# x in one tile of 128 pixels a frame for each pair of units, in place of a ring of four units

## The chip, the cores and the metric

The kernel runs on one core of a Trainium2 chip (one NeuronCore). The metric is the time of one execution on the device in microseconds; the median of several executions counts.

## What is computed

x has 128 frames of 1024 channels and 14 x 14 pixels, in clips of T = 8 frames. All arithmetic is float32.

```python
y = einsum('nchw,oc->nohw', x, w1) + b1                  # 1024 -> 512 channels
z = y as (clip, pixel, channel, time)
d = dwconv_t(z, wb1) + dwconv_t(z, wb2) + dwconv_t(z, wb3) + dwconv_t(z, wb4)   # 1, 3, 5, 7 taps over the 8 frames
out = x + einsum('nihw,oi->nohw', d, w2) + b2            # 512 -> 1024 channels
```

The four convolutions along time act on each of the 512 channels by itself and are summed, so they are one of 7 taps.

## The kernel before, in words

**Tiling.** A unit is 64 neighbouring pixels (SPAN) of all 8 frames of a clip, 512 columns. The pixels of all 16 clips are counted through (16 x 196 = 3136), so there are 49 units, and a unit that holds the end of a clip has two pieces (`pieces`, L41). Channels lie on the 128 partitions in blocks: 8 blocks of x and of the result (KB), 4 of y (MB). A block of a unit is 128 x 512 numbers, 256 KB.

**Pairs.** Unit 0 goes by itself. The other 48 make 24 pairs, a(p) = 2p + 1 and b(p) = 2p + 2 (L205 to L209). The first matrix product of a pair is done by Strassen's scheme (in Winograd's form): the four quarters B11, B21 (unit a, channel halves 0 and 1) and B12, B22 (unit b) enter 7 products in place of 8. Each float32 product is three products of rounded halves (hi*hi, hi*lo, lo*hi). ScalarE rounds an operand to `q_hi` (L462), VectorE subtracts to give `q_lo` (L726); there are two operand buffers, so an operand may be split while the one before is used.

**TensorE's order in pair p (L411 to L432):** A11_B11 (x of unit a, half 0), A12_B21 (unit a, half 1), the second matrix product `conv2` of the unit a(p-1), S3_T3, conv2 of b(p-1), S2_T2, A22_T4, S1_T1, S4_B22. A product is 24 matmuls of 512 columns, a conv2 96. In each product k = 0 and k = 2 of four wait for the two halves of `q_lo` (L331, L332). The sums T2, T3, T4 are made by VectorE from x of both units (`sum_t`, L736).

**Results.** `conv2` adds to a PSUM bank that ScalarE has seeded with x + b2 (`seed`, L548). `take_out` (L556) copies a finished block over x of the same block in its tile, and then seeds a later one. So x of a unit lives until its results are stored.

**The ring.** `xs` (L92) has room for RING = 4 units. Unit u is in place u % 4. The place 3 holds the raw w1 until all its parts are split and summed (`raw`, L121), so unit 3 is loaded after that (L276 to L281).

**SyncE's queue (L236 to L303)** issues all loads and stores of x, in one order written out by hand. Start: w1 and unit 0 in turns, unit 1, two quarters of w2, unit 2, two quarters of w2, then unit 3 behind the waits for w1. After that, for each unit u: `store(u, j)` for the four quarters j (two blocks each, each behind the block's `o_read`), and then for each quarter a wait for its stores to land and the load of unit u + 4 (L283 to L289):

```python
            for u in range(UNITS - 1):
                for j in range(KB // 2):
                    store(u, j)
                if u + RING < UNITS:
                    for j in range(KB // 2):
                        sp.wait_ge(out_stored[u % RING][j], 16 * moved(u))
                        load(u + RING, j)
```

A DMA moves one block, or one piece of one: for each of 128 channels and 8 frames a run of 64 pixels (256 bytes), or of a piece's pixels.

**Who waits for x:** ScalarE's `split_x` (L464) and the seeds in `take_out` (L564), VectorE's `sum_t` for unit b (L742, L743), all for semaphores of a quarter of a unit, `x_loaded`. ScalarE's order of work in a pair stands in L601 to L691, VectorE's in L830 to L953.

Of the kernel before, what the change touches and what calls it, by code (L numbers as in the profile page):

```python
# [5 lines left out]
P = 128  # L6


def bottleneck_kernel(nc, x, w1, w2, small, small_sizes, out):
# [14 lines left out]
    RING = 4  # L24
# [28 lines left out]

    def loaded(u):

        return sum(2 * len(pieces(v)) for v in range(u % RING, u + 1, RING) if v > 0)
# [28 lines left out]
    with ctx:  # L85
# [6 lines left out]
        xs = sb("xs", [P, RING, KB, T, SPAN])  # L92
# [28 lines left out]
        raw = xs[:, 3, :, :, :].rearrange("p k t s -> p (k t s)").rearrange("p (k m o) -> p k m o", k=KB, m=MB)  # L121
# [18 lines left out]
        x_loaded = [[sem(f"x_loaded{r}_{j}") for j in range(KB // 2)] for r in range(RING)]  # L140
        out_stored = [[sem(f"out_stored{r}_{j}") for j in range(KB // 2)] for r in range(RING)]
# [54 lines left out]
        def x_of(u, k0, k1):  # L196
            return xs[:, u % RING, k0:k1, :, :].rearrange("p k t s -> p k (t s)")
# [38 lines left out]
        def _(sp):  # L236
            def load(u, j):
                for k in (2 * j, 2 * j + 1):
                    for clip, s, n, to in pieces(u):
                        sp.dma_start(xs[:, u % RING, k, :, to:to + n],  # L240
                                     x_v[clip, :, :, k, s:s + n]).then_inc(x_loaded[u % RING][j], 16)

            def store_block(u, k):
                sp.wait_ge(o_read, KB * u + k + 1)
                for clip, s, n, of in pieces(u):
                    sp.dma_start(out_v[clip, :, :, k, s:s + n],
                                 xs[:, u % RING, k, :, of:of + n]).then_inc(out_stored[u % RING][k // 2], 16)
# [13 lines left out]
            (clip, s, n, to), = pieces(0)  # L261
            for k in range(KB):
                load_w1(k)
                sp.dma_start(xs[:, 0, k, :, to:to + n], x_v[clip, :, :, k, s:s + n]).then_inc(x0_loaded[k], 16)
# [28 lines left out]
            (clip, s, n, of), = pieces(u)  # L293
            for h in range(2):
# [3 lines left out]
                             xs[:, u % RING, KB - 1, t, of:of + n]).then_inc(last_stored, 16)  # L298
            for u in range(UNITS - RING, UNITS):
                for j in range(KB // 2):  # L300
                    short = u == UNITS - 1 and j == KB // 2 - 1
                    sp.wait_ge(out_stored[u % RING][j], 16 * (moved(u) - (1 if short else 0)))
# [135 lines left out]
        def _(act):  # L438
# [21 lines left out]
            def split_b(n, h, raw):  # L460
                act.wait_ge(*used[n - 2])
                nc.scalar.activation(q_hi[:, n % 2, half(h), :], raw, ACT.Copy).then_inc(b_hi_ready, 1)  # L462

            def split_x(n, u, kh, h):  # L464
                act.wait_ge(x_loaded[u % RING][(KB // 4) * kh + h], 16 * loaded(u))
                split_b(n, h, x_half(u, kh, h))

            def split_t(p, i, h):
                act.wait_ge(t_ready, 8 * p + 2 * (i - S3_T3) + h + 1)
                split_b(operand_of(p, i), h, yd[:, T_AT[h], :, :])  # L470
# [77 lines left out]
            def seed(u, k):  # L548
# [4 lines left out]
                nc.scalar.activation(o_ps[k % OB][:, 0:COLS], x_of(u, k, k + 1)[:, 0, :], ACT.Identity,  # L553
                                     bias=b2_t[:, k:k + 1]).then_inc(o_seeded, 1)

            def take_out(u, k):  # L556
                act.wait_ge(o_done, KB * u + k + 1)
                nc.scalar.activation(x_of(u, k, k + 1)[:, 0, :], o_ps[k % OB][:, 0:COLS], ACT.Copy).then_inc(o_read, 1)  # L558
# [4 lines left out]
                if v < UNITS:  # L563
                    act.wait_ge(x_loaded[v % RING][n // 2], 16 * loaded(v))  # L564
# [134 lines left out]
            x_last = x_of(UNITS - 1, KB - 1, KB)[:, 0, :]  # L699
            for k in range(KB - 1):  # L700
                take_out(b(PAIRS - 1), k)
                if k == OB:
                    act.wait_ge(o_read, KB * (UNITS - 1) + k + 1)
                    nc.scalar.activation(last_ps[1][:, COLS // 2:COLS], x_last[:, COLS // 2:COLS], ACT.Identity,
                                         bias=b2_t[:, KB - 1:KB]).then_inc(last_seeded, 1)
            for h in range(2):
                act.wait_ge(last_done, h + 1)
                cols = slice(h * COLS // 2, (h + 1) * COLS // 2)
                nc.scalar.activation(x_last[:, cols], last_ps[h][:, cols], ACT.Copy).then_inc(last_read, 1)

        @block.vector
        def _(dve):
# [5 lines left out]
            def split_x0(k):  # L718
                dve.wait_ge(x0_hi_ready, k + 1)
                nc.vector.tensor_tensor(q_lo[:, k // KH, k % KH, :], x_of(0, k, k + 1)[:, 0, :],  # L720
                                        q_hi[:, k // KH, k % KH, :].bitcast(f32),
                                        ALU.subtract).then_inc(x0_lo_ready, 1)

            def split_b(n, g, h, raw):
                dve.wait_ge(b_hi_ready, 2 * g + h + 1)
                nc.vector.tensor_tensor(q_lo[:, n % 2, half(h), :], raw, q_hi[:, n % 2, half(h), :].bitcast(f32),  # L726
                                        ALU.subtract).then_inc(b_lo_ready, 1)
# [296 lines left out]
```

## Time and profile before

| | us |
|---|---|
| median of 3 runs | 2016.72 (2016.53 to 2017.17) |
| the profiled execution, its own time | 2017.59 |
| its span, first to last instruction | 2015.8 |
| TensorE busy | 2008.6 |
| VectorE busy | 1501.5 |
| ScalarE busy | 1211.1 |
| the x and result queue, share of 16 DMA engines | 92.1% |

The profile is one execution, taken by the hardware. Times are microseconds unless marked ns. Engines: PE is TensorE's matmuls, PEld its weight loads, DVE VectorE, ACT ScalarE, POOL GpSimd, SP SyncE; a q behind a name is the engine's sequencer, which waits and issues DMAs. L12 is line 12 of the kernel. "Idle" is time of an engine before an instruction, with the instruction or DMA whose end ended it. PEclk is the share of TensorE's clock that was granted. The mean duration of a matmul (389 ns) is longer than the distance of two starts, since matmuls are pipelined.

### The profile page before, as it was taken

The numbers are of one execution on the slowest core, as the hardware profiler recorded it, in microseconds if no ns is written. First come the engines' busy times: TensorE is split into PE (matmuls) and PEld (weight loads), VectorE is DVE, ScalarE is ACT, GpSimd is POOL, SyncE is SP. The second block draws the span as 40 slices with busy tenths as digits, with TensorE's granted clock in tenths as the row PEclk, the third lists the DMA queues.
The fourth block names the chain that finished last, engine by engine and source line by source line (L and its number), as shares of the span: only waits on it lengthen the run. The fifth ranks groups of instructions, "written<-read, shape, count | busy, mean of one in ns | idle before, by whom it ended". The sixth has DMA issues, their size and how long they took to land.

```text
span 2015.8 us, 24293 instructions
## 1 busy us (share of the span) xinstructions
PE 2008.6 (100%) x8854; PEld 1659.0 (82%) x8854; DVE 1501.5 (74%) x2124; ACT 1211.1 (60%) x1739; POOL 2.3 (0%) x11
## 2 busy tenths in 40 slices
PE   9999999999999999999999999999999999999999
PEld 7878888888888888888888888888888888888887
DVE  7978686686776866868768678686686876867864
ACT  6665665666556556566566655665666556565565
POOL 0000000000000000000000000000000000000000
PEclk9999999999999999999999999999999999999999
DMA  9878969969699798998899998988969779598686
GB/s 210 108 123 83 127 85 108 122 71 137 86 98 129 62 128 97 95 141 63 112 102 103 125 87 101 98 114 103 107 91 98 135 83 114 88 117 117 78 63 84
DMA packets 1069592, 211.39 MB, mean 105 GB/s; under 512 B 1065376, under 2 KB 1069472, under 8 KB 1069472
## 3 DMA queue, kind: packets, MB, share of 16 engines
q1 hardware_dynamic: 1069328, 209.78, 92.1%
q8 instruction: 70, 1.15, 0.3%
q14 instruction: 50, 0.41, 0.1%
q10 hardware_dynamic: 144, 0.05, 0.0%
HBM read 107.00 MB, written 102.76 MB: 104 GB/s over the span
## 4 chain that ended last, share of the span: by engine, by line
PE 97%; DVE 2%; DMA 0%; ACT 0%; issue 0%; SPq 0%; DVEq 0%; ACTq 0%
PE o_ps L355 17%; PE o_ps L357 17%; PE o_ps L356 17%; PE w_ps L338 8%; PE w_ps L339 8%; PE w_ps L340 8%; PE z_ps L339 6%; PE z_ps L338 6%; PE z_ps L340 6%; DVE yd L786 1%; PE o_ps L394 0%; PE o_ps L397 0%; PE o_ps L400 0%; DVE q_lo L726 0%; DMA xs<-x_dram 0%; DVE yd L759 0%
## 5 line engine op out<-in xcount | busy, mean ns | idle before, releaser
L786 DVE SCALAR_TENSOR_TENSOR yd<-yd,params 128x448 f32<-128x448 f32 (+2 forms) x1176 | 644.1, 611 | 0.0
L355 PE MATMUL o_ps<-q_hi,w_hi 128*128 128x512 f32 x1564 | 608.6, 389 | 0.7 <-ACT o_ps L553 0.6
L356 PE MATMUL o_ps<-q_lo,w_hi 128*128 128x512 f32 x1564 | 608.4, 389 | 0.0
L357 PE MATMUL o_ps<-q_hi,w_lo 128*128 128x512 f32 x1564 | 608.4, 389 | 0.0
L726 DVE TENSOR_TENSOR q_lo<-yd,q_hi 128x1024 fp32r<-128x1024 f32 x192 | 232.5, 1222 | 317.3 <-ACT q_hi L462 317.3
L558 ACT ACTIVATE xs<-o_ps 128x512 f32<-128x512 f32 x391 | 229.4, 587 | 219.2 <-PE o_ps L357 217.3
L462 ACT ACTIVATE q_hi<-yd 128x1024 fp32r<-128x1024 f32 x192 | 200.0, 1054 | 257.2 <-DVE yd L753 175.6
L355 PEld LDWEIGHTS o_ps<-q_hi,w_hi 128*128 128x128 f32 x1564 | 293.5, 188 | 62.4 <-ACT o_ps L553 1.0
L357 PEld LDWEIGHTS o_ps<-q_hi,w_lo 128*128 128x128 f32 x1564 | 293.5, 188 | 61.0
L356 PEld LDWEIGHTS o_ps<-q_lo,w_hi 128*128 128x128 f32 x1564 | 293.5, 188 | 60.9
L338 PE MATMUL w_ps<-q_hi,wc_hi 128*128 128x512 f32 x768 | 298.9, 389 | 0.7 <-DVE q_lo L726 0.7
L340 PE MATMUL w_ps<-q_hi,wc_lo 128*128 128x512 f32 x768 | 298.8, 389 | 0.0
L339 PE MATMUL w_ps<-q_lo,wc_hi 128*128 128x512 f32 x768 | 298.8, 389 | 0.0
L553 ACT ACTIVATE o_ps<-xs,params 128x512 f32<-128x512 f32 x392 | 271.4, 693 | 37.1 <-ACT xs L558 1.5
L726 DVE TENSOR_TENSOR q_lo<-xs,q_hi 128x1024 fp32r<-128x1024 f32 x144 | 175.6, 1220 | 78.9 <-ACT q_hi L462 78.6
L338 PE MATMUL z_ps<-q_hi,wc_hi 128*128 128x512 f32 x576 | 224.1, 389 | 0.0
L339 PE MATMUL z_ps<-q_lo,wc_hi 128*128 128x512 f32 x576 | 224.1, 389 | 0.0
L340 PE MATMUL z_ps<-q_hi,wc_lo 128*128 128x512 f32 x576 | 224.1, 389 | 0.0
L462 ACT ACTIVATE q_hi<-xs 128x1024 fp32r<-128x1024 f32 x144 | 144.7, 1052 | 103.2 <-PE w_ps L340 63.5
L792 DVE TENSOR_TENSOR q_lo<-yd,q_hi 128x512 fp32r<-128x512 f32 x196 | 124.4, 686 | 78.0 <-ACT q_hi L546 78.0
L338 PEld LDWEIGHTS w_ps<-q_hi,wc_hi 128*128 128x128 f32 x768 | 144.1, 188 | 31.0 <-DVE q_lo L726 1.1
L340 PEld LDWEIGHTS w_ps<-q_hi,wc_lo 128*128 128x128 f32 x768 | 144.1, 188 | 29.9
(54 smaller groups left out, 1331.2 us busy)
## 6 DMA issues: line engine op xcount, KB each, us to landing
xs<-x_dram SPq DMA_DIRECT2D x272, 256.0 KB, 5.2
out_dram<-xs SPq DMA_DIRECT2D x271, 256.0 KB, 6.4
xs<-x_dram SPq DMA_DIRECT2D x16, 240.0 KB, 3.9
out_dram<-xs SPq DMA_DIRECT2D x16, 240.0 KB, 6.0
xs<-x_dram SPq DMA_DIRECT2D x16, 224.0 KB, 4.3
out_dram<-xs SPq DMA_DIRECT2D x16, 224.0 KB, 7.9
xs<-x_dram SPq DMA_DIRECT2D x16, 208.0 KB, 4.1
out_dram<-xs SPq DMA_DIRECT2D x16, 208.0 KB, 6.6
```

The costliest lines, as they stand in the source:

```text
L338: nc.tensor.matmul(o, hi, qh, start=(k == 0 and starts), stop=False, skip_group_check=adds)
L339: nc.tensor.matmul(o, hi, ql, start=False, stop=False, skip_group_check=adds)
L340: last = nc.tensor.matmul(o, lo, qh, start=False, stop=(k == KH - 1), skip_group_check=adds)
L355: nc.tensor.matmul(o, hi, q_hi[:, n % 2, j, :], start=False, stop=False, skip_group_check=True)
L356: nc.tensor.matmul(o, hi, q_lo[:, n % 2, j, :], start=False, stop=False, skip_group_check=True)
L357: last = nc.tensor.matmul(o, lo, q_hi[:, n % 2, j, :], start=False, stop=(j == MB - 1), skip_group_check=True)
L462: nc.scalar.activation(q_hi[:, n % 2, half(h), :], raw, ACT.Copy).then_inc(b_hi_ready, 1)
L553: nc.scalar.activation(o_ps[k % OB][:, 0:COLS], x_of(u, k, k + 1)[:, 0, :], ACT.Identity, bias=b2_t[:, k:k + 1]).then_inc(o_seeded, 1)
L558: nc.scalar.activation(x_of(u, k, k + 1)[:, 0, :], o_ps[k % OB][:, 0:COLS], ACT.Copy).then_inc(o_read, 1)
L726: nc.vector.tensor_tensor(q_lo[:, n % 2, half(h), :], raw, q_hi[:, n % 2, half(h), :].bitcast(f32), ALU.subtract).then_inc(b_lo_ready, 1)
L786: nc.vector.scalar_tensor_tensor(d, yd[:, y_of(p, q), c, of], taps[:, m, tap:tap + 1], d, ALU.mult, ALU.add).then_inc(sides_done[q], 1)
L792: nc.vector.tensor_tensor(q_lo[:, n % 2, m, :], yd[:, place_of(u, m), m % MH, :], q_hi[:, n % 2, m, :].bitcast(f32), ALU.subtract).then_in ...
```

## The change

`xs` becomes two tiles, one for the even and one for the odd pairs, each with 128 neighbouring pixels a frame: unit a in the first 64, unit b in the others. A pair is loaded at once, with one DMA for a block of both units: runs of 128 pixels (512 bytes), or two pieces where the 128 pixels hold the end of a clip. A quarter of pair p + 2 is loaded when that quarter is stored of both a(p) and b(p), and the loads are issued in between b(p)'s stores, one quarter behind them. Unit 0 has a place of its own, `x0`, in the first half of the odd pairs' tile, and the raw w1 lies in its second half; so of pair 1 the quarters 2 and 3 are loaded after w1 is done with, and the quarters 0 and 1 after unit 0 is stored. In the start pair 0 is loaded ahead of all of w2. Reads and writes of x by ScalarE and VectorE go frame by frame (64 elements in a row, then a step of 128), by `x_block` and `by_frames`; their counts and sizes are the same. The diff's core (left out: renamed arguments, the same `by_frames` edit at the other uses of x):

```diff
...
-    def pieces(u):
-        found, at, end = [], u * SPAN, (u + 1) * SPAN
+    def pieces(at, n=SPAN):
+        found, to, end = [], 0, at + n
         while at < end:
-            n = min(end - at, HW - at % HW)
-            found.append((at // HW, at % HW, n, at - u * SPAN))
-            at += n
+            m = min(end - at, HW - at % HW)
+            found.append((at // HW, at % HW, m, to))
+            at, to = at + m, to + m
         return found
-    def moved(u):
-        return sum(2 * len(pieces(v)) for v in range(u % RING, u + 1, RING))
-    def loaded(u):
-        return sum(2 * len(pieces(v)) for v in range(u % RING, u + 1, RING) if v > 0)
+    def pieces_of(u):
+        return pieces(u * SPAN)
+    def pieces_of_pair(p):
+        return pieces((2 * p + 1) * SPAN, 2 * SPAN)
+    def loaded(p):
+        return sum(2 * len(pieces_of_pair(v)) for v in range(p % 2, p + 1, 2))
+    def stored(u):
+        return sum(2 * len(pieces_of(v)) for v in range((u - 1) % 4 + 1, u + 1, 4)) if u else 2
...
-        xs = sb("xs", [P, RING, KB, T, SPAN])
+        xs = [None, None]
+        xs[0] = sb("xs0", [P, KB, T, 2 * SPAN])
+        x1_at = nc.sbuf_base
+        xs[1] = sb("xs1", [P, KB, T, 2 * SPAN])
+        x0 = nc.alloc_sbuf_tensor_at("x0", [P, KB, T, SPAN], f32, offset=x1_at)
+        raw = nc.alloc_sbuf_tensor_at("raw", [P, KB, MB, P], f32, offset=x1_at + 4 * KB * COLS)
...
-        raw = xs[:, 3, :, :, :].rearrange("p k t s -> p (k t s)").rearrange("p (k m o) -> p k m o", k=KB, m=MB)
...
         def x_of(u, k0, k1):
-            return xs[:, u % RING, k0:k1, :, :].rearrange("p k t s -> p k (t s)")
+            if u == 0:
+                return x0[:, k0:k1, :, :]
+            side_of = SPAN * ((u - 1) % 2)
+            return xs[(u - 1) // 2 % 2][:, k0:k1, :, side_of:side_of + SPAN]
+        def x_block(u, k):
+            return x_of(u, k, k + 1)[:, 0, :, :]
+        def by_frames(v):
+            if len(v.shape) == 2:
+                return v.rearrange("p (t s) -> p t s", s=SPAN)
+            return v.rearrange("p k (t s) -> p k t s", s=SPAN)
+        def store_of(u):
+            return out_stored[(u - 1) % 4] if u else out0_stored
...
-            def load(u, j):
+            def load(p, j):
                 for k in (2 * j, 2 * j + 1):
-                    for clip, s, n, to in pieces(u):
-                        sp.dma_start(xs[:, u % RING, k, :, to:to + n],
-                                     x_v[clip, :, :, k, s:s + n]).then_inc(x_loaded[u % RING][j], 16)
+                    for clip, s, n, to in pieces_of_pair(p):
+                        sp.dma_start(xs[p % 2][:, k, :, to:to + n],
+                                     x_v[clip, :, :, k, s:s + n]).then_inc(x_loaded[p % 2][j], 16)
             def store_block(u, k):
                 sp.wait_ge(o_read, KB * u + k + 1)
-                for clip, s, n, of in pieces(u):
+                for clip, s, n, of in pieces_of(u):
                     sp.dma_start(out_v[clip, :, :, k, s:s + n],
-                                 xs[:, u % RING, k, :, of:of + n]).then_inc(out_stored[u % RING][k // 2], 16)
+                                 x_block(u, k)[:, :, of:of + n]).then_inc(store_of(u)[k // 2], 16)
             def store(u, j):
                 for k in (2 * j, 2 * j + 1):
                     store_block(u, k)
+            def load_again(p, j):
+                for u in (a(p - 2), b(p - 2)):
+                    sp.wait_ge(store_of(u)[j], 16 * stored(u))
+                load(p, j)
...
             for j in range(KB // 2):
-                load(1, j)
-            load_w2(0)
-            load_w2(1)
-            for j in (0, 2, 1, 3):
-                load(2, j)
-            load_w2(2)
-            load_w2(3)
+                load(0, j)
+            for j in range(KB // 2):
+                load_w2(j)
             sp.wait_ge(w1_lo_ready, len(PARTS))
             sp.wait_ge(s_ready[2], 1)
             sp.wait_ge(s_ready[4], 1)
             sp.wait_ge(s_lo_ready[S3_T3], 1)
+            for j in range(KB // 4, KB // 2):
+                load(1, j)
             for j in range(KB // 2):
-                load(3, j)
-            for u in range(UNITS - 1):
+                store(0, j)
+            for j in range(KB // 4):
+                for h in (2 * j, 2 * j + 1):
+                    sp.wait_ge(store_of(0)[h], 16 * stored(0))
+                load(1, j)
+            for p in range(PAIRS):
                 for j in range(KB // 2):
-                    store(u, j)
-                if u + RING < UNITS:
-                    for j in range(KB // 2):
-                        sp.wait_ge(out_stored[u % RING][j], 16 * moved(u))
-                        load(u + RING, j)
+                    store(a(p), j)
+                if p == PAIRS - 1:
+                    break
+                for j in range(KB // 2):
+                    store(b(p), j)
+                    if j > 0 and p + 2 < PAIRS:
+                        load_again(p + 2, j - 1)
+                if p + 2 < PAIRS:
+                    load_again(p + 2, KB // 2 - 1)
...
             def split_x0(k):
                 act.wait_ge(x0_loaded[k], 16)
-                nc.scalar.activation(q_hi[:, k // KH, k % KH, :], x_of(0, k, k + 1)[:, 0, :],
+                nc.scalar.activation(by_frames(q_hi[:, k // KH, k % KH, :]), x_block(0, k),
                                      ACT.Copy).then_inc(x0_hi_ready, 1)
...
             def split_b(n, h, raw):
                 act.wait_ge(*used[n - 2])
-                nc.scalar.activation(q_hi[:, n % 2, half(h), :], raw, ACT.Copy).then_inc(b_hi_ready, 1)
+                nc.scalar.activation(by_frames(q_hi[:, n % 2, half(h), :]), raw, ACT.Copy).then_inc(b_hi_ready, 1)
             def split_x(n, u, kh, h):
-                act.wait_ge(x_loaded[u % RING][(KB // 4) * kh + h], 16 * loaded(u))
+                p = (u - 1) // 2
+                act.wait_ge(x_loaded[p % 2][(KB // 4) * kh + h], 16 * loaded(p))
                 split_b(n, h, x_half(u, kh, h))
...
             def take_out(u, k):
                 act.wait_ge(o_done, KB * u + k + 1)
-                nc.scalar.activation(x_of(u, k, k + 1)[:, 0, :], o_ps[k % OB][:, 0:COLS], ACT.Copy).then_inc(o_read, 1)
+                nc.scalar.activation(x_block(u, k), by_frames(o_ps[k % OB][:, 0:COLS]), ACT.Copy).then_inc(o_read, 1)
...
```

## Rows read from the trace of the kernel before

**Rows 1.** The page: span, busy time by engine, the chain that ended last

```profile
span 2015.8 us, 24293 instructions
...
PE 2008.6 (100%) x8854; PEld 1659.0 (82%) x8854; DVE 1501.5 (74%) x2124; ACT 1211.1 (60%) x1739; POOL 2.3 (0%) x11
...
PE 97%; DVE 2%; DMA 0%; ACT 0%; issue 0%; SPq 0%; DVEq 0%; ACTq 0%
```

**Rows 2.** Waits: who waited for whom, us in total, times, longest us

```profile
ACT q_hi L447 <- DMA xs<-x_dram: 5.8, 8, 1.5
```

**Rows 3.** DMA queues of the page: packets, MB, share of 16 engines

```profile
q1 hardware_dynamic: 1069328, 209.78, 92.1%
```

**Rows 4.** Timeline of SyncE, 1000 to 1110 us: start us, us, what

```profile
1025.03 16.51 SPq L240 DMA_DIRECT2D xs<-x_dram  x16
1041.59 29.73 SPq L246 DMA_DIRECT2D out_dram<-xs  x16
```

**Rows 5.** Timelines of ScalarE and TensorE around a pair's start, same columns

```profile
983.26 2.01 ACT L462 ACTIVATE q_hi<-xs 128x1024 fp32r<-128x1024 f32 x2 [1.67 <-PE z_ps L340]
...
988.44 0.39 PE L338 MATMUL z_ps<-q_hi,wc_hi 128*128 128x512 f32 x1
...
995.24 0.39 PE L338 MATMUL w_ps<-q_hi,wc_hi 128*128 128x512 f32 x1
...
1030.65 0.58 ACT L558 ACTIVATE xs<-o_ps 128x512 f32<-128x512 f32 x1
...
1070.04 0.39 PE L338 MATMUL z_ps<-q_hi,wc_hi 128*128 128x512 f32 x1
```

**Rows 6.** Busy time in stretches of cut second units' stores; last columns: PEclk, DMA share, GB/s

```profile
313.00:338.00 25.00, 25.00 (x112) 20.71 (x111) 18.19 (x20) 16.65 (x21) 0.00 (x0) 1.00 1.34 82
...
1048.00:1079.00 31.00, 31.00 (x138) 25.66 (x138) 24.80 (x32) 19.74 (x25) 0.00 (x0) 1.00 1.35 66
```

**Rows 7.** The same view: uncut stores, cut loads, uncut loads

```profile
969.00:981.00 12.00, 12.00 (x55) 9.94 (x54) 8.80 (x10) 7.22 (x10) 0.00 (x0) 1.00 1.41 117
1033.00:1044.00 11.00, 11.00 (x51) 9.09 (x50) 5.24 (x7) 7.08 (x12) 0.00 (x0) 1.00 1.03 148
1082.00:1088.00 6.00, 6.00 (x28) 4.95 (x28) 6.00 (x12) 2.11 (x4) 0.00 (x0) 1.00 1.08 223
```

**Rows 8.** The tile view of the results, 917 to 947 us (unit 21)

```profile
L246 SPq DMA_DIRECT2D out_dram<-xs x16: 372/583/2127, 921.3 to 945.1; - x16
...
DMA to landing us min/median/max: 3.4/7.0/10.2
```

**Rows 9.** Timeline of VectorE, 978 to 1006 us: start us, us, what

```profile
984.35 1.22 DVE L726 TENSOR_TENSOR q_lo<-xs,q_hi 128x1024 fp32r<-128x1024 f32 x1 [0.69 <-ACT q_hi L462]
```

**Rows 10.** Timelines of ScalarE, SyncE, TensorE at the start; landing of stores issued until 87.0

```profile
33.80 1.05 ACT L457 ACTIVATE w_hi<-w_raw 128x1024 fp32r<-128x1024 f32 x1
...
60.84 14.32 SPq L240 DMA_DIRECT2D xs<-x_dram  x16
75.20 13.10 SPq L246 DMA_DIRECT2D out_dram<-xs  x8
...
66.45 0.58 ACT L558 ACTIVATE xs<-o_ps 128x512 f32<-128x512 f32 x1
...
88.98 0.39 PE L338 MATMUL z_ps<-q_hi,wc_hi 128*128 128x512 f32 x1
...
DMA to landing us min/median/max: 9.4/9.8/10.2
```

**Rows 11.** Timeline of the warm-up matmuls, and stretches at the end (PEclk before DMA share)

```profile
1.31 4.20 PE L408 MATMUL o_ps<-zeros 128*128 128x512 bf16 x10 [1.31 <-POOL zeros L307]
...
2012.00:2014.00 2.00, 0.00 (x0) 0.00 (x0) 0.00 (x0) 0.30 (x1) 0.00 (x0) 1.00 1.09 100
2015.00:2015.80 0.80, 0.00 (x0) 0.00 (x0) 0.00 (x0) 0.00 (x0) 0.00 (x0) 0.86 0.00 0
```

**Rows 12.** The tile view of xs on SyncE, the load issued at 1025.03

```profile
DMA to landing us min/median/max: 6.0/6.0/6.0
```

More of the change, by code:

```diff
@@ L23, in bottleneck_kernel @@
     UNITS = CLIPS * HW // SPAN
-    RING = 4
     PAIRS = (UNITS - 1) // 2
@@ L139, in bottleneck_kernel @@
         params_loaded = sem("params_loaded")
-        x_loaded = [[sem(f"x_loaded{r}_{j}") for j in range(KB // 2)] for r in range(RING)]
-        out_stored = [[sem(f"out_stored{r}_{j}") for j in range(KB // 2)] for r in range(RING)]
+        x_loaded = [[sem(f"x_loaded{r}_{j}") for j in range(KB // 2)] for r in range(2)]
+        out0_stored = [sem(f"out0_stored{j}") for j in range(KB // 2)]
+        out_stored = [[sem(f"out_stored{r}_{j}") for j in range(KB // 2)] for r in range(4)]
         pool_step = sem("pool_step")
@@ L259, in load_w2 @@
                              w2[:, :, 2 * j:2 * j + 2, :]).then_inc(w2_loaded[j], 16)
-            (clip, s, n, to), = pieces(0)
+            (clip, s, n, to), = pieces_of(0)
             for k in range(KB):
                 load_w1(k)
-                sp.dma_start(xs[:, 0, k, :, to:to + n], x_v[clip, :, :, k, s:s + n]).then_inc(x0_loaded[k], 16)
+                sp.dma_start(x0[:, k, :, to:to + n], x_v[clip, :, :, k, s:s + n]).then_inc(x0_loaded[k], 16)
             for n in range(KB, len(PARTS)):
@@ L292, in _ @@
                 store_block(u, k)
-            (clip, s, n, of), = pieces(u)
+            (clip, s, n, of), = pieces_of(u)
             for h in range(2):
@@ L297, in _ @@
                 sp.dma_start(out_v[clip, :, t, KB - 1, s:s + n],
-                             xs[:, u % RING, KB - 1, t, of:of + n]).then_inc(last_stored, 16)
-            for u in range(UNITS - RING, UNITS):
+                             x_block(u, KB - 1)[:, t, of:of + n]).then_inc(last_stored, 16)
+            for u in range(UNITS - 4, UNITS):
                 for j in range(KB // 2):
                     short = u == UNITS - 1 and j == KB // 2 - 1
-                    sp.wait_ge(out_stored[u % RING][j], 16 * (moved(u) - (1 if short else 0)))
+                    sp.wait_ge(store_of(u)[j], 16 * (stored(u) - (1 if short else 0)))
             sp.wait_ge(last_stored, 32)
@@ L563, in take_out @@
                 if v < UNITS:
-                    act.wait_ge(x_loaded[v % RING][n // 2], 16 * loaded(v))
+                    p = (v - 1) // 2
+                    act.wait_ge(x_loaded[p % 2][n // 2], 16 * loaded(p))
                     act.wait_ge(o_read, KB * u + k + 1)
@@ L698, in _ @@
             take_out(a(PAIRS - 1), KB - 1)
-            x_last = x_of(UNITS - 1, KB - 1, KB)[:, 0, :]
+            x_last = x_block(UNITS - 1, KB - 1)
             for k in range(KB - 1):
@@ L708, in _ @@
                 cols = slice(h * COLS // 2, (h + 1) * COLS // 2)
-                nc.scalar.activation(x_last[:, cols], last_ps[h][:, cols], ACT.Copy).then_inc(last_read, 1)
+                t = slice(h * T // 2, (h + 1) * T // 2)
+                nc.scalar.activation(x_last[:, t, :], by_frames(last_ps[h][:, cols]), ACT.Copy).then_inc(last_read, 1)
         @block.vector
@@ L725, in split_b @@
                 dve.wait_ge(b_hi_ready, 2 * g + h + 1)
-                nc.vector.tensor_tensor(q_lo[:, n % 2, half(h), :], raw, q_hi[:, n % 2, half(h), :].bitcast(f32),
-                                        ALU.subtract).then_inc(b_lo_ready, 1)
+                nc.vector.tensor_tensor(by_frames(q_lo[:, n % 2, half(h), :]), raw,
+                                        by_frames(q_hi[:, n % 2, half(h), :]).bitcast(f32), ALU.subtract).then_inc(b_lo_ready, 1)
             def split_x(p, i, h):
@@ L733, in split_t @@
             def split_t(p, i, h):
-                split_b(operand_of(p, i), b_of(p, i), h, yd[:, T_AT[h], :, :])
+                split_b(operand_of(p, i), b_of(p, i), h, by_frames(yd[:, T_AT[h], :, :]))
             def sum_t(p, i, h):
@@ L739, in sum_t @@
                 b12, b22 = x_half(b(p), 0, h), x_half(b(p), 1, h)
-                t = yd[:, T_AT[h], :, :]
+                t = by_frames(yd[:, T_AT[h], :, :])
                 if i == S3_T3:
-                    dve.wait_ge(x_loaded[b(p) % RING][h], 16 * loaded(b(p)))
-                    dve.wait_ge(x_loaded[b(p) % RING][KB // 4 + h], 16 * loaded(b(p)))
+                    dve.wait_ge(x_loaded[p % 2][h], 16 * loaded(p))
+                    dve.wait_ge(x_loaded[p % 2][KB // 4 + h], 16 * loaded(p))
                     if h == 0:
```

10 lines of the change are left out of this document (5 added, 5 removed).

## The prediction

> **What bounds the kernel now.** I read the shares and the chain of waits first. TensorE works 2008.6 of 2015.8 us (8854 matmuls, 0.227 us each) and 97% of the chain is its own matmuls [rows 1]. So no other engine and no transfer sets the time today: faster loads can win nothing but the 7 us in which TensorE rests, and those lie at the two ends. The waits show no wait of the steady state for a DMA; the one named belongs to the first eight blocks [rows 2]. The question is only whether the change makes x late.
>
> Then the queue. All x and all results go through one queue, whose packets take 92.1% of 16 engines' time [rows 3], in runs of 64 pixels (256 bytes) and less. In one pair period (pair 12) SyncE issues the 16 loads of unit 27 for 16.5 us and right behind them the 16 stores of unit 24 for 29.7 us [rows 4]. Today x of the first unit of a pair is loaded as soon as the first old unit is stored, and only the second unit's waits for the second. Unit 27 is issued from 1025 to 1041.5 and its first product starts at 1070 [rows 4, 5], some 30 us ahead. This distance is what the change spends.
>
> **The price of a transfer.** A unit that crosses a clip's end is cut in two, so its 8 blocks are 16 DMAs of 128 KB on average, with as many rows (1024) each as an uncut block has. In stretches that hold little but stores of a cut second unit the queue moves 82, 77, 69, 66, 68, 69 and 82 GB/s (seven rows of one kind; the first and the slowest stand in [rows 6]); 131.1 KB by these is s = 1.60, 1.70, 1.90, 1.99, 1.93, 1.90 and 1.60 us a DMA. These are all seven such units (6, 12, 18, 24, 30, 36, 42). Uncut stores: 117 GB/s, 262.1 KB, 2.24 us. Uncut loads: 223 GB/s, 1.18 us. Cut loads: 148 GB/s, 0.89 us for 131.1 KB [rows 7]. So a store is priced by its rows rather than its bytes, a load by both.
>
> **Part 1, the loads.** Before, 48 units need 504 load DMAs (33 uncut, 15 cut). After, 24 pairs need 312 (9 uncut, 15 cut). A cut pair moves 4.19 MB in 16 DMAs of 262.1 KB, rows of 256 bytes on average. I take l = 1.18 us, the uncut load of today, which has the same mean row. Bounds: 0.89 us (size counts for nothing), and 1.48 us (two cut loads and one more uncut one per block of 512 KB, halved). The queue's work falls, but TensorE doesn't wait for it today, so this saving is worth nothing.
>
> **Part 2, the wait moves, in the steady state.** Count from T, the start of a pair's first product on TensorE (988.44 for pair 12); the next T is 81.6 us later (1070.04) [rows 5]. The first result block of the second old unit is ready at T + 42.8 (1030.65 + 0.58) [rows 5]; a store lands at the earliest 3.4 us after its issue [rows 8]. The new order on SyncE is: store blocks 0-1, store 2-3, wait for 0-1 to land, load quarter 0, store 4-5, wait, load quarter 1, store 6-7, wait, load quarter 2, wait for 6-7, load quarter 3. For a cut second unit the queue never runs dry in that list (16 stores at 1.9 us outlast results that come every 2.7 us), so the last quarter lands at T + 42.8 + 3.4 + 15 s + 16 l.
>
> When is it needed? The split of a half takes 2.3 us from ScalarE's start to VectorE's end (983.26 to 984.35 + 1.22), and the fourth quarter's product part starts on TensorE 6.8 us after the next T (995.24 against 988.44) [rows 5, 9]. So the four quarters have to be there at next T - 2.3, - 0.9, + 3.1 and + 4.5; the last one is T + 86.1. The stall of TensorE is 15 s + 16 l - 39.9 = 15 s - 21.0: 3.0, 4.5, 7.5, 8.9, 8.0, 7.5 and 3.0 us. The seven sum to 42.4 us. Nothing hides it: one product more or less is all that ScalarE and VectorE run ahead, as only two operand buffers exist.
>
> It happens in each third pair (2, 5, 8, ... 20), since such a pair's successor by two starts 60 pixels further in the clip and is cut as well. The others: neither unit cut, T + 42.8 + 3.4 + 7 x 2.24 + 16 x 1.18 = T + 80.8, 5 us early. First unit cut: its stores land until 945.1 + 10.2 = 955.3, that is T + 48.5 in that period (its T is 988.44 - 81.6 = 906.8) [rows 8]; then 8 stores and 8 uncut loads of 512 KB at no more than 2.36 us give T + 85.3, 1 us early at worst. I count both as nothing.
>
> **Part 3, the start.** Unit 0 and w1 now lie where pair 1's x will. Quarters 2 and 3 of pair 1 are issued from 60.8, as unit 3 is now; half of its 14.3 us of issues puts the first store at 68.0. All results of unit 0 are there by then (the last one's copy starts at 66.45 [rows 10]). Today those 8 stores take from 75.20 to 87.0 + 10.2 = 97.2, that is 22.0 us [rows 10]; so the last lands at 90.0 and quarters 0 and 1 (8 DMAs, the second behind all eight stores) at 99.4. They are needed at 88.98 - 0.9 = 88.1, 88.98 being the T of pair 1 [rows 10]. Stall: 11.3 us (9.0 with l = 0.89, 13.7 with 1.48). The load of pair 0 goes ahead of w2: its 8 DMAs of 512 KB cost 8 x 1.18 = 9.4 us more ahead of the first w2 quarter if bytes count in full, and none if rows do. Today the split of that quarter begins at 33.80, 55 us before pair 1 and one product before the conv2 that reads it [rows 10]; that product, 24 x 0.227 = 5.4 us, covers the middle of the two: 0, bounds 0 and 5.
>
> **Part 4, the clock.** The granted clock is still full from 2012 to 2014, where TensorE has no matmul left, and is 0.86 of full on average from 2015.0 to 2015.8, so it fell to the lower of its two levels, 1.2 from 2.4 GHz, after over 3 us of rest. The ten warm-up matmuls took 4.2 us, 0.42 each, against 0.23 for the same 512 columns later [rows 1, 11]. Taking the same loss of 0.19 x 10 = 1.9 us for each rest of over 3.5 us, and such rests in the start and in the four longest stalls: 10 us. Bounds 0 and 16.
>
> **Part 5, the access shapes.** Reads and writes of x by frames stay the same counts of elements. They are under other work: VectorE, the busier of the two engines that touch x, is at 74% [rows 1, 2]. Price 0; if a frame's edge cost time, that cover would first have to go.
>
> **Sum.** 42.4 + 11.3 + 0 + 10 = 64 us on the profiled execution's 2017.6 (its span 2015.8 and 1.8 around it); its median of runs is 2016.7, 0.9 less, so 2081. With all low ends: 15 s - 25.6 gives 0, 0, 2.9, 4.3, 3.4, 2.9, 0 = 13.5, with 9.0 at the start and no clock 22.5: 2039. With all high ends: 42.4 + 7 x 4.8 + 13.7 + 5 + 16 = 111: 2128.
>
> **Rivals.** (a) *Loads run beside stores* instead of behind them. Then the last quarter lands four loads after the last store, 15 s + 4 l - 39.9, below zero for all seven, and only the start stays: 90.0 + 4.7 - 88.1 = 6.6, with the clock 8.5: 2025, still slower. For it: with stores alone the engines' packets take 1.34 and 1.35 of the engines' time [rows 6], so packets overlap. Against it: the load issued at 1025.03 while a store was under way landed after 6.0 us, though a store of an empty queue lands in 3.4 [rows 8, 12]. The Trainium skill, DMA: Bandwidth & Descriptors, section "Two DMAs through the same engine are not ordered", says that descriptors of one queue start in order but are pipelined, with the engine's read and write sides as separate queues; by that rule the sum would lean to 2025, and the 6.0 us speak against it.
>
> (b) *Not slower.* The place is the last wait for a store ahead of quarter 3. It decides when 15 s + 16 l falls under 39.9 for every unit (s of 1.35 with l of 1.18 does it), and at the start when the eight stores land by 83 instead of 90. That takes stores a third cheaper than in any stretch shown, for instance if today's loads between them are what slows them. TensorE then stays at its own 2008.6: 2017, perhaps 2 to 3 less or more.
>
> (c) *Uncut pairs are late too*, if rows of 512 bytes load at over 2.4 us a DMA: eight more stalls of some 5 us on top of the high end, 2160.
>
> (d) *The change does less than it says*: if SyncE's waits cost nothing because every store has landed anyway, that is (b).
>
> **How the numbers follow.** Chances: forecast 0.78, (a) 0.11, (b) 0.08, (c) 0.03. The predicted time is the forecast's 2081. Its own range, 2039 to 2128, is narrowed a little at the top, where all terms would have to be high together, and drawn down to take in part of (a): 2028 to 2120. 0.2% of the time, 4 us, is what a measurement can tell here. Slower: the forecast, (a) and (c), less a remainder of (a) with a start that fits: 0.90. Same 0.08. Faster 0.02, since only a few us of rest exist.
>
> **What would show it.** Waits of ScalarE's split (line 462's successor) for the DMA of xs: one at the start of some 11 us, then seven of 3 to 9 us, in pairs 4, 7, ... 22, 245 us apart, by far the longest in the middle, in the quarters 2 and 3 and not in 0 and 1. The granted clock under full speed behind the longest. The queue's share well under 92%, with 312 loads. Wrong would be: no such waits (a or b); waits in every pair (c); stalls with another releaser, a VectorE or ScalarE line (part 5).

## The result, and the profile after

| | before | after |
|---|---|---|
| median of runs, us | 2016.78 (2016.53 to 2017.17) | 2058.36 (2055.86 to 2061.31) |
| the profiled execution, its own time | 2017.59 | 2058.47 |
| its span | 2015.8 | 2056.7 |

The ratio is 1.0206, with a 95% interval of 1.0195 to 1.0218: 41.6 us slower. The forecast was 2081, in a range of 2028 to 2120, so the time lies inside the range, 23 us below the single number.

The page of the profile after, the lines that answer to [rows 1, 3]:

```profile
span 2056.7 us, 24191 instructions
...
PE 2019.2 (98%) x8854; PEld 1661.2 (81%) x8854; DVE 1502.6 (73%) x2124; ACT 1212.1 (59%) x1739; POOL 2.1 (0%) x11
...
q1 hardware_dynamic: 869648, 209.77, 67.0%
...
PE 80%; SPq 11%; DVE 4%; DMA 3%; ACT 1%; issue 1%; DVEq 0%; ACTq 0%
```

The queue does less than before (870 thousand packets for 1069 thousand, 67.0% for 92.1%), and the kernel is slower: the queue's share bounded nothing. The chain that ended last now runs through SyncE and DMAs, 14% together, where 97% of it was TensorE. VectorE and ScalarE are as busy as before, to about 1 us, and the pairs that wait for no load still take 81.60 us; so the access by frames costs nothing. The waits, us in all, times, longest:

```profile
ACT q_hi L500 <- DMA xs<-x_dram: 64.3, 21, 11.0
...
PE w_ps L376 <- DVE q_lo L767: 20.0, 12, 2.9
...
PE z_ps L376 <- ACT yd L520: 10.8, 1, 10.8
```

L500 is the split of x on ScalarE (L462 before). It waits for x itself, which it never did after the start [rows 2].

**The start.** Timelines of SyncE, ScalarE and TensorE:

```profile
62.44 8.06 SPq L266 DMA_DIRECT2D xs<-x_dram  x8
70.54 12.07 SPq L272 DMA_DIRECT2D out_dram<-x  x8
82.72 12.44 SPq L266 DMA_DIRECT2D xs<-x_dram  x8
...
95.32 1.06 ACT L500 ACTIVATE q_hi<-xs 128x1024 fp32r<-128x1024 f32 x1 [11.03 <-DMA xs<-x_dram]
99.47 1.06 ACT L500 ACTIVATE q_hi<-xs 128x1024 fp32r<-128x1024 f32 x1 [3.10 <-DMA xs<-x_dram]
100.44 1.25 ACT L520 ACTIVATE yd<-z_ps,params 128x512 f32<-128x512 f32 x2
...
101.16 0.80 PE L376 MATMUL z_ps<-q_hi,wc_hi 128*128 128x512 f32 x1 [10.79 <-ACT yd L520]
```

The second load quarter is there at 99.47 (forecast 99.4), and pair 1 starts at 101.16 where it was 88.98 [rows 10]. The last row names something that the forecast had not: TensorE waits for L520, `begin`, which empties the PSUM bank z_ps of the product before it in that bank. It needs no x at all. It stands behind the two splits in ScalarE's order, so it waits with them.

One smaller delay lies ahead of this one. Pair 0 is now loaded with unit 2 in the same DMAs, so its fourth quarter comes later: ScalarE waits for it, and TensorE for ScalarE and VectorE. Neither wait was there before.

```profile
34.26 1.06 ACT L500 ACTIVATE q_hi<-xs 128x1024 fp32r<-128x1024 f32 x1 [1.48 <-DMA xs<-x_dram]
...
36.63 0.50 PE L376 MATMUL w_ps<-q_hi,wc_hi 128*128 128x512 f32 x1 [0.72 <-DVE q_lo L767]
```

Pair 0's third product starts at 63.01 where it was 61.78. In this kernel it costs nothing, since pair 1 waits much longer for its own x, but it comes back in experiment 7.

**A late pair in the steady state**, pair 10, which takes the place of the cut unit 18. SyncE, ScalarE, TensorE:

```profile
807.01 8.85 SPq L272 DMA_DIRECT2D out_dram<-xs  x8
816.99 6.62 SPq L266 DMA_DIRECT2D xs<-x_dram  x4
823.65 4.47 SPq L272 DMA_DIRECT2D out_dram<-xs  x4
828.22 7.15 SPq L266 DMA_DIRECT2D xs<-x_dram  x4
835.42 4.99 SPq L272 DMA_DIRECT2D out_dram<-xs  x4
840.50 11.04 SPq L266 DMA_DIRECT2D xs<-x_dram  x8
...
851.26 1.06 ACT L500 ACTIVATE q_hi<-xs 128x1024 fp32r<-128x1024 f32 x1 [5.33 <-DMA xs<-x_dram]
855.69 1.06 ACT L500 ACTIVATE q_hi<-xs 128x1024 fp32r<-128x1024 f32 x1 [3.37 <-DMA xs<-x_dram]
...
846.06 0.39 PE L376 MATMUL z_ps<-q_hi,wc_hi 128*128 128x512 f32 x1
...
853.72 0.47 PE L376 MATMUL w_ps<-q_hi,wc_hi 128*128 128x512 f32 x1 [2.06 <-DVE q_lo L767]
...
858.06 0.80 PE L376 MATMUL w_ps<-q_hi,wc_hi 128*128 128x512 f32 x1 [2.52 <-DVE q_lo L767]
...
934.74 0.39 PE L376 MATMUL z_ps<-q_hi,wc_hi 128*128 128x512 f32 x1
```

Read TensorE's rows first: pair 10 takes from 846.06 to 934.74, 88.7 us instead of 81.6. Its second product stops twice for VectorE's low part, which waits for ScalarE's split, which waits for the load. The last quarter is there at T + 9.6 (855.69 - 846.06), and was allowed T + 4.5. SyncE's rows show the interleaved order: from 807.01 on it has something to issue until 851.5, so this is a queue with work in it all the time, not a queue at rest behind a semaphore.

The starts of all pairs, read from TensorE's rows in the same way, give where the time went. Before, each pair from 2 on took 81.60.

| longer by, us | start | pair 1 | 4 | 7 | 10 | 13 | 16 | 19 | 22 | all others |
|---|---|---|---|---|---|---|---|---|---|---|
| forecast (without the clock) | 11.3 | - | 3.0 | 4.5 | 7.5 | 8.9 | 8.0 | 7.5 | 3.0 | 0 |
| measured | 12.2 | 1.8 | 2.4 | 4.5 | 7.1 | 5.1 | 3.9 | 3.8 | 0.8 | 0.0 |

**The clock.** Stretches of half clock, busy time of TensorE second (PEclk is the third number from the end):

```profile
93.81:104.05 10.24, 2.89 (x7) 2.34 (x8) 5.32 (x8) 5.63 (x8) 0.00 (x0) 0.50 0.52 101
854.98:861.81 6.83, 4.31 (x11) 2.98 (x10) 5.03 (x9) 3.51 (x5) 0.00 (x0) 0.50 0.00 0
1605.91:1609.32 3.41, 3.41 (x9) 2.64 (x8) 3.41 (x7) 0.60 (x2) 0.00 (x0) 0.50 0.00 0
sum 20.48, PE 10.62 PEld 7.96 DVE 13.76 ACT 9.75 POOL 0.00; mean PE 3.54 PEld 2.65 DVE 4.59 ACT 3.25 POOL 0.00
```

Three times TensorE ran at 1.2 of 2.4 GHz, each time in or behind a stall: at pair 1's start, in pair 10 and in pair 19. Of 10.6 busy us at half speed, half at most is loss: 5 us, within the figures of the table above. Most of pair 1's 1.8 us is this: its first product took 6.9 us (101.16 to 108.08) where a product takes 5.4.

### The profile page after: what moved, and what is told of

It reads as the page before. It is cut to its first block, busy times and chain, and to the rows that moved or that the text cites. A ratio compares the mean times of both kernels' runs of the same rounds, so it can differ in the third digit from the quotient of the medians.

```text
span 2056.7 us, 24191 instructions
## 1 busy us (share of the span) xinstructions
PE 2019.2 (98%) x8854; PEld 1661.2 (81%) x8854; DVE 1502.6 (73%) x2124; ACT 1212.1 (59%) x1739; POOL 2.1 (0%) x11
## 4 chain that ended last, share of the span: by engine, by line
PE 80%; SPq 11%; DVE 4%; DMA 3%; ACT 1%; issue 1%; DVEq 0%; ACTq 0%
PE o_ps L393 16%; PE o_ps L395 16%; PE o_ps L394 16%; SPq L266 7%; PE w_ps L376 6%; PE w_ps L378 6%; PE w_ps L377 6%; PE z_ps L376 4%; PE z_ps L378 4%; PE z_ps L377 4%; SPq L272 3%; DVE yd L827 2%; DMA xs<-x_dram 2%; DVE q_lo L767 1%; ACT q_hi L500 1%
## 5 line engine op out<-in xcount | busy, mean ns | idle before, releaser
L500 ACT ACTIVATE q_hi<-yd 128x1024 fp32r<-128x1024 f32 x192 | 200.2, 1055 | 256.9 <-DVE yd L794 175.4
L597 ACT ACTIVATE xs<-o_ps 128x512 f32<-128x512 f32 x383 | 225.0, 587 | 193.4 <-PE o_ps L395 191.1
L592 ACT ACTIVATE o_ps<-xs,params 128x512 f32<-128x512 f32 x384 | 266.5, 694 | 36.7 <-ACT xs L597 1.5
L500 ACT ACTIVATE q_hi<-xs 128x1024 fp32r<-128x1024 f32 x144 | 146.3, 1055 | 162.8 <-DMA xs<-x_dram 64.3
```

Of the source, the lines that this page charges most:

```text
L500: nc.scalar.activation(by_frames(q_hi[:, n % 2, half(h), :]), raw, ACT.Copy).then_inc(b_hi_ready, 1)
L592: nc.scalar.activation(by_frames(o_ps[k % OB][:, 0:COLS]), x_block(u, k), ACT.Identity, bias=b2_t[:, k:k + 1]).then_inc(o_seeded, 1)
L597: nc.scalar.activation(x_block(u, k), by_frames(o_ps[k % OB][:, 0:COLS]), ACT.Copy).then_inc(o_read, 1)
```

## The experiments

All kernels below were made from the changed one. They ran in three sets, each with the kernel before beside it: set 1 (experiments 1 to 4, before 2017.44 us), set 2 (5 and 6, 2017.76) and set 3 (7 and a repeat of the change, 2017.16). Which set a kernel is from turned out to matter.

**1. Give each unit its own wait back.** The tile, its layout and the start stay. The rows of the loads are 64 pixels again; experiment 3 shows that narrow rows alone make the change slower, so a gain here is not theirs.

```diff
                 for j in range(KB // 2):
                     store(a(p), j)
+                load_unit_again(a(p + 2))
...
                 for j in range(KB // 2):
                     store(b(p), j)
-                    if j > 0 and p + 2 < PAIRS:
-                        load_again(p + 2, j - 1)
+                load_unit_again(b(p + 2))
```

> The tile of 128 pixels, the frame-wise access and the start stay; from pair 2 on x is loaded unit by unit again, each unit right behind the stores of the unit four before it, with rows of 64 pixels. If the wait for both old units makes the cost (mine), the seven steady stalls of the profile after (2.4, 4.4, 7.1, 5.1, 3.9, 3.8, 0.8 us by the distance of two pairs' starts, 27 us in all) go and only the start's 12.2 and the 1.8 behind it stay: 2031 (2028 to 2036). If the tile's layout or the access by frames cost anything, the time stays near 2058, with stalls that end on VectorE or ScalarE in every pair.

2033.4 us (ratio 1.0080, 1.0065 to 1.0095). No pair from 2 on is longer than 81.60, and the split of x waits four times in the whole kernel, all at the start:

```profile
ACT q_hi L529 <- DMA xs<-x_dram: 19.2, 4, 12.2
```

So the wait for the second unit makes the steady stalls, and the tile with its access by frames costs nothing.

**2. No cut units.** The kernel reads and writes other pixels than it should and leaves some unwritten; its transfers have the same bytes in whole blocks.

```diff
     def pieces_of(u):
-        return pieces(u * SPAN)
+        if u == UNITS - 1:
+            return pieces(HW - SPAN)
+        return pieces(u // 3 * HW + u % 3 * SPAN)
...
     def pieces_of_pair(p):
-        return pieces((2 * p + 1) * SPAN, 2 * SPAN)
+        at = (2 * p + 1) * SPAN
+        return pieces(at - max(0, at % HW + 2 * SPAN - HW), 2 * SPAN)
```

> The change with other places: units are stored at pixels 0, 64 and 128 of a clip and pairs loaded from a place in one clip, so no DMA is cut; it reads and writes other pixels than the reference's, and leaves some unwritten. Loads and stores move the same bytes in 8 DMAs a unit or pair. If stores of a cut second unit (16 DMAs of 1.5 to 1.8 us) are what makes a pair late (mine), no steady stall is left and the start loses about 10: 2029 (2025 to 2034). If the wait for both units' stores makes each pair late by itself, stalls stay in pairs without cuts: over 2045.

2029.2 us (1.0057, 1.0041 to 1.0074), with no steady stall. The wait for both units stands in every pair here, and costs nothing by itself; it does where the second unit's stores are 16 DMAs. This edit makes the loads whole as well, but cut loads alone are not enough: in the change pairs 5, 8, ... 20 have them, behind a second unit that is not cut, and lose nothing.

**3. Narrow rows in the loads.**

```diff
     def pieces_of_pair(p):
-        return pieces((2 * p + 1) * SPAN, 2 * SPAN)
+        later = [(clip, s, n, SPAN + to) for clip, s, n, to in pieces((2 * p + 2) * SPAN)]
+        return pieces((2 * p + 1) * SPAN) + later
```

> The change as it is, its waits and its order, but each pair loaded with rows of 64 pixels (two DMAs a block, three where it holds a clip's end) in place of 128. If loads are priced by the queue (mine): a cut pair's load costs 16 x 0.89 + 8 x 1.18 = 23.7 us in place of 16 x 1.13 = 18.1, so 5.6 more in each of the seven late pairs, some 3 in each of the seven that follow a pair with no cut (now 0.3 to 2.6 us after their first product's start, 4.5 allowed), 3 at the start, and some clock: 2120 (2095 to 2145). If only the wait for the stores counts and the width of a row nothing: 2058.

2173.7 us (1.0778, 1.0758 to 1.0797), above the range given. The pairs expected are the late ones (4, 7, ... 22 by 10.1 to 15.6 us, 2, 5, ... 20 by 3.7 to 7.4), and two pairs with no cut of their own, 12 and 9, joined by 1.1 and 1.6. Part of the miss is the set's own level (experiment 5): against the change's 2091.3 in set 2 the narrow rows cost 82 us, where 62 were expected. So the wide rows are a gain to the change: without them the same waits would cost far more.

**4. Only the start in another order.**

```diff
+            store(0, 0)
+            store(0, 1)
             sp.wait_ge(w1_lo_ready, len(PARTS))
...
+            load(1, 0)
             for j in range(KB // 4, KB // 2):
                 load(1, j)
-            for j in range(KB // 2):
-                store(0, j)
+            store(0, 2)
+            store(0, 3)
...
+            load(1, 1)
```

> Only the start is changed: the first four blocks of unit 0 are stored ahead of the waits for w1, then quarter 0 of pair 1 is loaded, then quarters 2 and 3, then the other four blocks are stored and quarter 1 loaded. If the start's stall is eight stores and two load quarters one behind the other (mine), quarter 0 lands by 70 and quarter 1 by 85, pair 1 starts at 89 instead of 101, and the time falls by 12 to 14: 2045 (2042 to 2048). The seven steady stalls stay at 27 us. If the start waits for something else (w2 behind pair 0), it stays near 2058.

2084.6 us (1.0335, 1.0319 to 1.0350): a miss twice over. Pair 1 starts at 97.8, not 89: quarter 1 waits for the other four stores, which I had put behind three load quarters, and its split starts at 96.13. Pair 2 was longer too, by 1.5. And the steady stalls were 6.3, 6.9, 8.5, 10.2, 8.7, 7.6 and 6.6 us, 55 in all, though that part of the code is the change's own.

**5. The change itself again, with its new start beside it.** No edit.

> The changed kernel itself once more, beside the runs below. start_first, whose code from pair 1 on is that of the change, had steady stalls of 6.2, 6.9, 8.5, 10.1, 8.6, 7.6 and 6.6 us (54 in all) where the change had 27. Theory 1: chips differ in the speed at which the queue takes mixed loads and stores, and the change itself gives 2080 to 2095 on the chip of these runs. Theory 2: the start's order shifts later phases (it cannot through TensorE, whose pairs are 81.6 us apart in both), and the change gives 2058 again.

> The changed start once more, to be read against the change on the same chip: by theory 1 it is 3 to 6 us faster than the change here (pair 1 starts at 97.8 instead of 101.2), by theory 2 some 26 slower.

The change: 2091.3 us (1.0363, 1.0348 to 1.0379). The new start: 2083.8 (1.0333, 1.0315 to 1.0350), 7.6 faster, a little over the 3 to 6 that I gave; 5.2 of it is pair 1's earlier start. So the number of theory 1 came: the set's level raised both, not the start's order, and the new order is a gain of 7.6, not a loss of 26. In set 3 the change took 2074.0 (1.0282, 1.0268 to 1.0296):

> The changed kernel a third time, as the measure for the two beside it. It gave 2058.4 in the first comparison and 2091.3 in a later one, with the kernel before at 2016.8 and 2017.8. If the speed of the mixed queue is the chip's, it is near one of the two; if it varies from day to day on one chip, anything between.

The same kernel at 2058, 2091 and 2074, while the kernel before stays within 1 us. The pairs by set:

| longer by, us | start | 4 | 7 | 10 | 13 | 16 | 19 | 22 | sum of the seven |
|---|---|---|---|---|---|---|---|---|---|
| first comparison | 12.2 | 2.4 | 4.5 | 7.1 | 5.1 | 3.9 | 3.8 | 0.8 | 27.6 |
| set 2 | 14.7 | 7.1 | 8.1 | 10.3 | 12.0 | 9.9 | 6.1 | 3.9 | 57.4 |
| set 3 | 13.4 | 4.8 | 7.2 | 8.1 | 8.8 | 6.5 | 5.6 | 2.0 | 43.0 |

Pair 1 was longer by 1.8 each time, and in set 2 pair 2 by 1.7.

The queue's row of the change's profile in set 2, against 67.0% for the same packets:

```profile
q1 hardware_dynamic: 869648, 209.77, 75.9%
```

The same transfers took the engines longer. The last quarter of pair 10 landed at T + 12.3 and not 9.6. The clock adds to it, since six of the seven stalls now ended with it halved; the sum of such stretches:

```profile
sum 61.44, PE 37.55 PEld 27.55 DVE 41.02 ACT 27.99 POOL 0.00; mean PE 5.36 PEld 3.94 DVE 5.86 ACT 4.00 POOL 0.00
```

37.6 busy us at half speed for 10.6, up to 13 us more of loss out of the 33 between the sets. Sets 1 and 2 ran on one chip, set 3 on another; which one the first comparison ran on is not known. The new start gave 2084.6 and 2083.8 us in sets 1 and 2, so on one chip the level held from set to set, and on another it was different. This speaks for the chip rather than the moment. It is not shown, since no chip was measured again after a longer time, and nothing here says what in the chip would make the queue slower.

**6. Is it the order in the queue, or the engines' time?** Two kernels in set 2, to be read against 2091.3. All loads behind all stores:

```diff
                 for j in range(KB // 2):
                     store(b(p), j)
-                    if j > 0 and p + 2 < PAIRS:
-                        load_again(p + 2, j - 1)
                 if p + 2 < PAIRS:
-                    load_again(p + 2, KB // 2 - 1)
+                    for j in range(KB // 2):
+                        load_again(p + 2, j)
```

> The change, but all four quarters of a pair's loads behind all stores of the second unit in SyncE's order. If one queue takes transfers one behind the other (mine), the last quarter lands at T + 46.2 + 15 s + 16 l whatever the order, and the stall of the cut pairs stays; quarter 0 then lands at T + 46.2 + 15 s + 4 l = T + 76, 3 ahead of its need, so the time is that of the change within 8 us, and pairs with an uncut second unit, whose loads now wait for T + 66 or so, land at T + 66 + 16 x 1.13 = T + 84, still in time. If the wait for each quarter's stores is what costs, this order has one wait in place of four and is faster by 10 or more; if loads run beside stores, taking that away costs 15 l or more in each pair: slower by 50 and more.

2100.6 us (1.0409, 1.0392 to 1.0426), 9.3 above the change, just over the 8 allowed. The cut pairs lose about what they lost (51.7 us for 57.4, counted with the pair ahead, where the first quarter now is late). Another 15 us (1.7 of them, pair 2's, were in the change too) came from pairs whose places are freed by an uncut second unit and whose own loads are cut; I had called them in time, but their first load stands behind a last store that lands at T + 72, not T + 66. With all loads behind the stores, the sum of the work is what counts, as the formula has it.

Loads on GpSimd's own queue:

```diff
+            for p in range(2, PAIRS):
+                for j in range(KB // 2):
+                    for u in (a(p - 2), b(p - 2)):
+                        pool.wait_ge(store_of(u)[j], 16 * stored(u))
...
+                            pool.dma_start(xs[p % 2][:, k, :, to:to + n],
```

> The change, but from pair 2 on the loads are issued by GpSimd on its own queue, each quarter behind the same waits; SyncE issues only stores. If the one queue's order is what makes loads late (rival a's half), loads no longer stand behind stores already issued and the steady stalls go: 2031 plus what the change's start costs, 2032 to 2040. If the 16 engines' time is what is short (mine: a store holds an engine whichever queue it is from), the last quarter comes about as late as before: within 15 us of the change. If GpSimd is slower to issue 1024 rows than SyncE (over 3 us a DMA), loads are late in every pair: over 2150.

2075.7 us (1.0291, 1.0271 to 1.0311), 15.7 faster than the change, and 42 above the kernel without steady stalls (experiment 1). No load stands in a queue behind stores here, and the seven pairs are still longer by 6.1, 6.2, 7.6, 9.4, 3.0, 6.0 and 5.6 us, 44 in all for 57:

```profile
q1 hardware_dynamic: 570128, 117.48, 48.8%
q0 software_dynamic: 28160, 92.29, 21.0%
...
ACT q_hi L499 <- DMA xs<-x_dram: 76.8, 19, 12.9
```

About a quarter of the steady loss goes with the second queue; three quarters stay. The engines' time for stores and loads together is the likely reason, but this run does not show it alone, because GpSimd's issues have a price of their own. For the last quarter of pair 10 it issued four loads in 7 us:

```profile
854.87 2.64 POOL L356 DMA_DIRECT2D xs<-x_dram  x3 [2.55 <-DMA out_dram<-xs]
860.96 0.88 POOL L356 DMA_DIRECT2D xs<-x_dram  x1 [3.45 <-issue]
```

So three quarters is the most that the engines' time can be, by this experiment. What is shown is that moving the loads to another queue does not end the stalls.

**7. Both faults taken out, and the smallest repair.** Set 3, beside the change at 2074.0. The start once more, now with the stores ahead of all but one load quarter:

```diff
+            store(0, 0)
+            store(0, 1)
             sp.wait_ge(w1_lo_ready, len(PARTS))
...
+            load(1, 0)
+            store(0, 2)
+            store(0, 3)
+            load(1, 2)
...
+            load(1, 1)
+            load(1, 3)
```

> x unit by unit again from pair 2 on, and a new order of the start: four blocks of unit 0 stored ahead of the waits for w1, quarter 0 loaded, the other four stored, quarter 2, then quarter 1 behind the stores, quarter 3. Mine: the steady stalls go (units_again) and quarter 1 lands by 88 to 90 instead of 99, so T of pair 1 is 89 to 92: 2018 to 2023, not faster than before, since TensorE's own work sets that. If TensorE waited for anything else of the change (the access by frames, the order of w2), 2025 or more.

> The same start; pairs 4, 7, ... 22, whose place is freed by a cut second unit, are loaded unit by unit, all others with rows of 128 pixels behind both units' stores, as in the change. Mine: only the late pairs mattered, so this is as fast as the one beside it within 3 us (2018 to 2026), though 16 of 24 pairs keep the change's waits. If every pair's wait for both units costs something, it lies well above, over 2035.

Unit by unit in all pairs: 2021.4 us (1.0021, 1.0012 to 1.0030). Unit by unit in pairs 4, 7, ... 22 alone: 2021.5 (1.0023, 1.0014 to 1.0032). Pair 1 starts at 90.8 and 91.2. The waits of the second one:

```profile
ACT q_hi L533 <- DMA xs<-x_dram: 9.8, 7, 3.2
```

Seventeen of the 24 pairs keep the change's wide rows, and 15 of them its wait for both units, and nothing is lost by them. Both are still 4 us above the kernel before: 1.8 and 2.2 us at pair 1's start and 1.8 in pair 1. Of the first, 1.4 and 1.5 are there in pair 0 already (its third product starts at 63.17 and 63.25 for 61.78): it is the late fourth quarter of pair 0. The second is not the clock, which stayed full; 1.0 of it is a longer wait of TensorE for ScalarE's seed, here in the first of the two kernels:

```profile
120.49 0.50 PE L426 MATMUL o_ps<-q_hi,w_hi 128*128 128x512 f32 x1 [1.57 <-ACT o_ps L624]
```

It was 0.57 before. What makes the seed later stays open. None can beat the kernel before by more than its few us of rest, since TensorE's 2009 us are in all of them; so a version much faster than both is not to be found in x's loads.

## Why the prediction was right, and where not

- **What bounds the kernel; less work for the queue is worth nothing.** Right: the queue's share fell from 92.1% to 67.0% and the time rose.
- **The place in the steady state.** Right: TensorE stalls in pairs 4, 7, ... 22 and no other, each with the load of xs as releaser, gone when the wait goes (experiment 1) or the cuts go (experiment 2).
- **The formula, 46.2 + 15 s + 16 l against 86.1.** Right in form: order alone changes it little (experiment 6). Its size was off in the first comparison: 27.6 us for 42.4, and the clock's share is in the 27.6. The term that was mis-sized most is s, "1.60, 1.70, 1.90, 1.99, 1.93, 1.90 and 1.60 us a DMA". For pair 13 the last store landed at T + 82.0 and the last load at T + 90.5. The last 8 loads took 8.5 us, l = 1.06; the 15 stores and 8 loads before them 82.0 - 46.2 = 35.8 us, so s = (35.8 - 8.5) / 15 = 1.82 for 1.99. The seven, worked out in this way, are 1.62, 1.66, 1.70, 1.81, 1.65, 1.65 and 1.47 us: near the forecast at pairs 4 and 7, and 8 to 15% below it in the other five. l was 1.07 to 1.22 for 1.18, a smaller part of the error. One term was too small: in the five pairs at full clock the stall is 0.6 to 0.7 us longer than the time by which the last quarter missed T + 86.1. Why, stays open. That the sum came out no further off is in part luck, since these errors have opposite signs. In set 2 the formula was too low, not too high (57.4, some of it the clock's). A price from one trace had an error that the range covered and the single number did not.
- **The start.** Right to 1 us (12.2 for 11.3). The quarter landed when forecast; the 0.9 us is `begin` behind the split in ScalarE's order, so x is needed 1.7 us ahead of T and not 0.9. Parts 2 and 3 count the operands alone; here it was the bank. Pricing pair 0's load ahead of w2 at nothing was right for this kernel's time, but by luck: pair 0's third product came 1.2 us late, chiefly for pair 0's own fourth quarter and not for w2, and pair 1's longer wait hid it (experiment 7 uncovers it).
- **The clock.** Right in kind, twice too large in the first comparison: at most 5 us for 10. Of the four longest steady stalls only pair 10's came with half clock; those of pairs 13, 7 and 16 left it full. Pair 19's, which was shorter, did not. In set 2 it was up to 19.
- **The access by frames.** Right: 0.
- **Rival (a), loads beside stores.** Not so for the most part: the steady stalls came, and pair 13's last load landed 8.5 us after its last store where (a) has 4.7. The Trainium skill (DMA: Bandwidth & Descriptors, section "Two DMAs through the same engine are not ordered") says that an engine's read and write sides are separate queues. Whatever overlap that allows, it did not hide the loads here. That s came out up to 15% lower between loads than alone may be a little of it, which no run here separates.
- **Rivals (b) and (c).** (b) did not come. Its conditions were also worked out loosely: stores landed by 83 would still leave 83 + 9.4 - 88.1 = 4.3 us at the start, and s of 1.35 is 16% under the cheapest stretch shown (1.60), a third only under the dearest. (c) did not come: rows of 512 bytes loaded at 1.80 us, under its 2.4. Two pairs with no cut of their own were late only with narrow rows (experiment 3), by 1.1 and 1.6 us.

## What to carry to other kernels

A kernel whose one engine is busy all the time gains nothing from lighter transfers, but it can lose by later ones: ask of each load how far ahead of its use it starts, and what the edit takes from that distance. Add up the transfers between the event that frees the buffer and the first use, at the price of the worst case and not of the average; here seven of the 24 pairs had twice the store DMAs ahead of their loads, and they alone were late after the start. Ask the same of the start by itself, where nothing is spare: it made 14 of the 41.6 us. And when a wait is lengthened, list what stands behind it on its engine, needed or not by the data: `begin` was stopped by a load that it never reads.

## What the runs showed of the hardware

A store of 1024 rows took 2.24 us with rows of 256 bytes, and 1.60 to 1.99 with half of that on average [rows 6, 7]: half the bytes saved 11 to 29%. A load grows with its rows: 0.89 us with 128 bytes on average, 1.18 with 256, and 1.80 with 512, from this stretch of the profile after, in which pair 0 is loaded (524.3 KB by 292 GB/s):

```profile
21.00:27.00 6.00, 6.00 (x28) 4.97 (x27) 5.44 (x9) 2.96 (x5) 0.00 (x0) 1.00 1.21 292
```

What I had not expected is that one kernel may hide a difference between sets that another shows: 2016.8 to 2017.8 us for the kernel before, 2058 to 2091 for the change, whose loads are just late. A comparison of two such variants holds only within a set. Experiment 4 read against the first comparison would have shown a loss of 26 us for an edit that gains 7.6.
